# Side work of VectorE in the attention slots, split around the mask product

**Trace summary.** The page is one execution under the profiler, slowest core; times in us unless marked ns, Lnnn a source line. Parts: engine busy times, 40 slices in busy tenths (PEclk is TensorE's granted clock), DMA queues, the critical chain, the costliest instruction groups (busy, mean ns, idle before and its releaser), DMA issues.

```text
span 706.8 us, 15350 instructions; the slowest of 8 cores (704.5 to 706.8 us)
## 1 busy us (share of the span) xinstructions
PE 673.1 (95%) x5642; PEld 414.6 (59%) x5642; DVE 563.1 (80%) x1160; ACT 380.6 (54%) x740; POOL 297.0 (42%) x362
## 2 busy tenths in 40 slices
PE   0799999999999999999999999999998999999997
PEld 0675555665557656566565657574654555566663
DVE  4876977798868788888888878889998777777873
ACT  3643455526546786677677867666863313333321
POOL 4310232203311496979797989797700010111100
PEclk9999999999999999999999999999999999999999
DMA  8999698988796588889897989898998744444221
GB/s 189 159 187 191 203 224 181 227 170 170 131 156 207 100 148 151 187 194 195 190 196 169 197 169 193 144 192 165 232 220 177 197 149 119 120 149 124 102 75 60
DMA packets 207675, 118.57 MB, mean 168 GB/s; under 512 B 175184, under 2 KB 190416, under 8 KB 207600
## 3 DMA queue, kind: packets, MB, share of 16 engines
q1 hardware_dynamic: 191424, 102.64, 62.6%
q0 software_dynamic: 16176, 14.94, 16.3%
HBM read 57.01 MB, written 32.77 MB: 127 GB/s over the span
## 4 chain that ended last, share of the span: by engine, by line
PE 47%; DVE 21%; issue 9%; ACT 9%; DMA 6%; POOL 6%; SPq 1%; DVEq 0%; ACTq 0%; POOLq 0%
PE psum L1263 10%; PE psum L1235 10%; PE psum L1291 9%; ACT P L755 7%; PE psum L1322 6%; PE psum L1334 4%; PE psum L1312 4%; DMA PT<-P 3%; DVE psum L987 3%; DVE nmx L1095 2%; DMA lnfa<-lta 2%; DVE P L1103 2%; PE psum L1370 2%; POOL rt L360 2%; POOL qT L374 2%
## 5 line engine op out<-in xcount | busy, mean ns | idle before, releaser
L755 ACT ACTIVATE P<-psum,nmx 128x384 bf16<-128x384 f32 x272 | 135.7, 585 | 86.1 <-DVE nmx L1095 71.1
L292 POOL TENSOR_SCALAR mv<-mv 128x1 f32<-128x1 f32 x53 | 12.2, 230 | 313.3 <-DVE mv L878 236.1
L1095 DVE TENSOR_REDUCE nmx<-psum 128x2 f32<-128x768 f32 x136 | 123.0, 945 | 3.8 <-PE psum L1370 3.6
L356 POOL TENSOR_TENSOR rt<-raw,cosr 128x512 f16<-128x512 f16 x60 | 74.5, 1242 | 41.9 <-ACT raw L706 34.7
L1103 DVE TENSOR_TENSOR P<-P,masks 128x1024 bf16<-128x1024 bf16 x68 | 68.0, 1001 | 26.1 <-ACT P L755 25.8
L360 POOL TENSOR_TENSOR rt<-raw,sinr 128x512 f16<-128x512 f16 x60 | 76.7, 1278 | 0.0
L1235 PE MATMUL psum<-xka,wk 128*128 128x256 f16 (+1 forms) x576 | 63.4, 273 | 4.7 <-DVE xka L938 4.7
L1322 PE MATMUL psum<-l2f,wqk 128*128 128x256 f16 (+1 forms) x576 | 64.9, 268 | 1.5 <-DMA l2f<-ln 1.4
L706 ACT ACTIVATE raw<-psum,qkb_sb 128x256 f16<-128x256 f32 (+2 forms) x144 | 58.1, 483 | 13.2 <-PE psum L1322 12.0
L1334 PE MATMUL psum<-wo,atfm 128*128 128x512 f16 x272 | 64.4, 380 | 0.8 <-DMA atfm<-attm 0.8
L1312 PE MATMUL psum<-wqv,l2f 128*128 128x512 f16 x272 | 64.3, 380 | 0.0
(11 more groups left out here) (127 smaller groups left out, 1043.2 us busy)
## 6 DMA issues: line engine op xcount, KB each, us to landing
xa<-x SPq DMA_DIRECT2D x17, 512.0 KB, 10.1
x<-xa SPq DMA_DIRECT2D x17, 512.0 KB, 6.3
xp<-x SPq DMA_DIRECT2D x17, 512.0 KB, 4.2
x<-xp SPq DMA_DIRECT2D x17, 512.0 KB, 3.2
xc<-x SPq DMA_DIRECT2D x16, 512.0 KB, 5.3
out<-xc SPq DMA_DIRECT2D x15, 512.0 KB, 2.9
ln<-l2t SPq DMA_DIRECT2D x18, 256.0 KB, 10.1
wk<-wk POOLq DMA_DIRECT2D x4, 512.0 KB, 21.8
```

What stands on the lines that cost most here:

```text
L356: g.tensor_tensor(AP(rt[0], ofs, tok(1)), AP(src, ofs, tok(1)), AP(cosr, ofs, [[256, 128], [0, 2], [1, 128 * n]]), ALU.mult)._wait_ge(*emp ...
L755: a.activation(P[n % 2][:, 384 * j:384 * (j + 1)], pb[j][:, 0:384], AF.Exp, bias=nmx[:, i:i + 1])._wait_ge(S["rowmax"], 2 * n + j // 2 + 1 ...
L1095: v.tensor_reduce(nmx[:, 4 * (n % 2) + 2 * b:4 * (n % 2) + 2 * b + 2], AP(psum, 1024 * b, [[4096, 128], [512, 2], [1, 384]]), AX.X, ALU.ma ...
```

**Old kernel.**

- median of 3 runs: 710.61 us (708.2 to 711.38)
- the profiled execution, its own time: 708.32 us
- its span, first to last instruction of the slowest core (core 4): 706.8 us
- spans of the 8 cores: 704.5 to 706.8 us
- PE busy: 673.1 us, 95% of the span
- DVE busy: 563.1 us, 80%
- ACT busy: 380.6 us, 54%
- POOL busy: 297.0 us, 42%
- mask products (L1103): 68, of 1001 ns in the mean; DVE idle ahead of them 26.1 us
- maxima (L1095): 136, of 945 ns
- scalings of stage c (L934, L951): 281 and 279 ns each, with overlaps
- exponentials (L755): 272, of 585 ns; ACT idle ahead of them 86.1 us, 71.1 of it for maxima

**Computes.**

```python
x = hidden                                        # (4, 4096, 1024) float32
x = x + 0.5 * ffn(layernorm(x))                   # the same weights in both ffn
x = x + attn(layernorm(x))
x = x + 0.5 * ffn(layernorm(x))

def ffn(x):                                       # x_prev: x one token earlier, 0 for the first
    xr = mu_r * x + (1 - mu_r) * x_prev
    xk = mu_k * x + (1 - mu_k) * x_prev
    r = sigmoid(xr @ W_r.T)
    k = square(relu(xk @ W_k.T))
    return r * (k @ W_v.T)

def attn(x):                                      # 16 heads of 64, rope on q and k
    q, k, v = split(x @ Wqkv + bias)
    p = softmax(q @ k.T / 8 + mask)               # mask: |i - j| <= 128
    return (p @ v) @ Wo + bias
```

**Modification.** In a slot of attention the side work of DVE is cut in two parts, part 0 issued ahead of `window` and part 1 behind it. A new function `beside(p, s, part)` holds the table of slots and is called twice in each slot. `stats3`: the first bn_stats with its waits is part 0, the second and bn_aggr are part 1. `mix_d`: part 0 takes the copy of the column before, the waits and the subtraction of blocks 0 to 3, part 1 that of blocks 4 to 7. `mix_k` and `mix_r`: part 0 takes four scalings, part 1 four and the addition. Gates: the first is part 0, the second part 1. `add_k` is all part 0. `mix_d("c", 1)` in (8, 3) stays whole behind `window`. In p = 10 there is no `window`, so the parts stand one behind the other. Calls of `mix_d`, `mix_k`, `mix_r` from outside the slots pass no part and do what they did.

```diff
--- before.py
+++ after.py
@@ -877,15 +877,17 @@
             step(v.bn_stats(w[:, 6:12], x[:, 512:1024]))
             v.bn_aggr(m[:, 0:2], w)._wait_ge(S["dve"], own[0]).then_inc(S[f"stat_{st}"], 1)
 
-        def stats3(r):
+        def stats3(r, part):
             m, w, x = mv[:, r % 4, :], bn[:, r % 4, :], xp[(r + 1) % 2]
+            if part:
+                step(v.bn_stats(w[:, 6:12], x[:, 512:1024]))
+                v.bn_aggr(m[:, 0:2], w)._wait_ge(S["dve"], own[0]).then_inc(S["stat_c"], 1)
+                return
             if r > 4:
                 v.wait_ge(S["appl_c"], r - 4)
             else:
                 v.wait_ge(S["appl_a"], 18)
             step(v.bn_stats(w[:, 0:6], x[:, 0:512])._wait_ge(*emptied(("W", r, 1))))
-            step(v.bn_stats(w[:, 6:12], x[:, 512:1024]))
-            v.bn_aggr(m[:, 0:2], w)._wait_ge(S["dve"], own[0]).then_inc(S["stat_c"], 1)
 
         def stats2(r):
             rows = slice(96, 128) if r == 0 else slice(0, 128)
@@ -896,10 +898,13 @@
             step(v.bn_stats(w[:, 6:12], x[:, 512:1024]))
             v.bn_aggr(m[:, 0:2], w)._wait_ge(S["dve"], own[0]).then_inc(S["stat2"], 1)
 
-        def mix_d(st, p):
+        def mix_d(st, p, part=None):
             B = bufs[st]
             lf, xr = B["ln_fm"][place(st, p)], B["xr"][place(st, p)]
             lo = 96 if st == "a" and p == 0 else 0
+            if part == 1:
+                step(v.tensor_tensor(xr[:, 4:8, :], lf[:, 4:8, 16:272], lf[:, 4:8, 15:271], ALU.subtract))
+                return
             prev = AP(lf, 15 + lo, [[2176, 128], [272, 8], [1, 1]])
             if st == "a" and p == 0:
                 step(v.memset(prev, 0.0))
@@ -918,23 +923,27 @@
                 v.wait_ge(*full(("r" + st, p - 2, 1, 1)))
             elif st == "c":
                 v.wait_ge(*full(("K" if p == 1 else "Q", 8, 3)))
-            last = v.tensor_tensor(xr[:, :, lo:256], lf[:, :, 16 + lo:272], lf[:, :, 15 + lo:271], ALU.subtract)._wait_ge(S["dve"], own[0])
+            cs = slice(0, 8 if part is None else 4)
+            last = v.tensor_tensor(xr[:, cs, lo:256], lf[:, cs, 16 + lo:272], lf[:, cs, 15 + lo:271], ALU.subtract
+                                   )._wait_ge(S["dve"], own[0])
             if st == "c" and p == 1:
                 last.then_inc(S["diff"], 1)
             else:
                 step(last)
 
-        def mix_k(st, p):
+        def mix_k(st, p, part=None):
             B = bufs[st]
             lf, xr, xk = B["ln_fm"][place(st, p)], B["xr"][place(st, p)], B["xk"][place(st, p)]
-            if turns(st, p):
+            if turns(st, p) and part != 1:
                 v.wait_ge(*full(("k" + st, p - 2, 3)))
             lo = 96 if st == "a" and p == 0 else 0
-            for c in range(8):
+            for c in range(0 if part != 1 else 4, 8 if part != 0 else 4):
                 last = v.tensor_scalar(xk[:, c, lo:256], xr[:, c, lo:256], mu[:, 8 + c:9 + c], None, ALU.mult)
                 if c == 0:
                     last._wait_ge(S["dve"], own[0])
             step(last)
+            if part == 0:
+                return
             v.tensor_tensor(xk[:, :, lo:256], xk[:, :, lo:256], lf[:, :, 16 + lo:272], ALU.add)._wait_ge(S["dve"], own[0]).then_inc(S[f"mixk_{st}"], 1)
 
         def add_k(i):
@@ -943,13 +952,15 @@
             v.tensor_tensor(xk[:, own_half, :], xk[:, own_half, :], lf[:, own_half, 16:272], ALU.add
                             )._wait_ge(S["scaled"], i + 1).then_inc(S["mixk_c"] if i else S["left"], 1)
 
-        def mix_r(st, p):
+        def mix_r(st, p, part=None):
             B = bufs[st]
             lf, xr = B["ln_fm"][place(st, p)], B["xr"][place(st, p)]
             lo = 96 if st == "a" and p == 0 else 0
-            for c in range(8):
+            for c in range(0 if part != 1 else 4, 8 if part != 0 else 4):
                 last = v.tensor_scalar(xr[:, c, lo:256], xr[:, c, lo:256], mu[:, c:c + 1], None, ALU.mult)
             step(last)
+            if part == 0:
+                return
             v.tensor_tensor(xr[:, :, lo:256], xr[:, :, lo:256], lf[:, :, 16 + lo:272], ALU.add)._wait_ge(S["dve"], own[0]).then_inc(S[f"mixr_{st}"], 1)
 
         def square(st, p, u):
@@ -1147,6 +1158,27 @@
                             AP(psum, 2048, [[4096, 128], [65, 4], [1, 64]]),
                             AP(rz, 0, [[4, 128], [1, 4], [0, 64]]), ALU.mult)._wait_ge(S["dve"], own[0]).then_inc(S["ev4"], 1)
 
+        def beside(p, s, part):
+
+            if s in (1, 5):
+                r = 2 * p - 4 + s // 4
+                if 1 <= r <= EARLY:
+                    stats3(r, part)
+            if (p, s) == (8, 3) and part:
+                mix_d("c", 1)
+            if (p, s) in ((8, 5), (8, 6)) and not part:
+                add_k(s - 5)
+            if (p, s) in ((9, 1), (10, 0)):
+                mix_r("c", 1 if p == 9 else 2, part)
+            if (p, s) in ((9, 3), (10, 3)):
+                mix_d("c", p - 7, part)
+            if (p, s) in ((9, 5), (10, 4)):
+                mix_k("c", p - 7, part)
+            if (p, s) in ((9, 6), (9, 7), (10, 6), (10, 7)):
+                gate("c", p - 8, s - 6, part)
+            if (p, s) == (10, 5):
+                mix_r("c", 3, part)
+
         for p in range(11):
             for s in range(8):
                 for i, key in enumerate(b_units(p, s) or [None]):
@@ -1162,38 +1194,10 @@
                     maxima(*group(p, s))
                 if summed(p, s):
                     normalise(*summed(p, s))
+                beside(p, s, 0)
                 if group(p, s):
                     window(*group(p, s))
-                if s == 1 and 1 <= 2 * p - 4 <= EARLY:
-                    stats3(2 * p - 4)
-                if s == 5 and 1 <= 2 * p - 3 <= EARLY:
-                    stats3(2 * p - 3)
-                if (p, s) == (8, 3):
-                    mix_d("c", 1)
-                if (p, s) == (8, 5):
-                    add_k(0)
-                if (p, s) == (8, 6):
-                    add_k(1)
-                if (p, s) == (9, 1):
-                    mix_r("c", 1)
-                if (p, s) == (9, 3):
-                    mix_d("c", 2)
-                if (p, s) == (9, 5):
-                    mix_k("c", 2)
-                if (p, s) in ((9, 6), (9, 7)):
-                    gates("c", 1, s - 6)
-                if (p, s) == (10, 0):
-                    mix_r("c", 2)
-                if (p, s) == (10, 3):
-                    mix_d("c", 3)
-                if (p, s) == (10, 4):
-                    mix_k("c", 3)
-                if (p, s) == (10, 5):
-                    mix_r("c", 3)
-                if (p, s) == (10, 6):
-                    gates("c", 2, 0)
-                if (p, s) == (10, 7):
-                    gates("c", 2, 1)
+                beside(p, s, 1)
         for p in range(3, LAST + 1):
             if p > 3:
                 gates("c", p - 1, 1)
```

**Forecast.** PE was taken to bound the kernel nearly everywhere. Terms 2.1 - 0.5 + 2.4 = 4.0 us took the profiled 708.32 to 704.3, or 706.6 us against the median of 710.61; range 703.7 to 711.0.

**Effect.** The edit hardly moved the run time (-0.31%).

The changed kernel takes 707.34 us in the median against 709.89 of the kernel before beside it, ratio 0.9969 (95% interval 0.9958 to 0.998), and in a second comparison 0.9965 (0.9946 to 0.9984). By these ratios the gain is 2.2 to 2.5 us where 4.0 were forecast; the time forecast was 706.6.

The account below looks back on a forecast made before the run.

Parts of the forecast that it names:

- Statistics, 2.1: Tiles 1 to 7, 262 to 390 us: one bn_stats ahead of the mask product gains 2.1 us, bounds 1.2 and 3.2.
- the terms of tiles 1 and 2: Early statistics: idle or a wait for POOL takes one bn_stats, and PE's holds behind cover it; 0.60 us gained each.
- tiles 4 and 6: Early statistics: POOL's chain ends last, so earlier DVE only lengthens ACT's wait; 0.10 us for tile 4, 0 for tile 6.
- The add, 0.5 lost: add_k halves in (8,5), (8,6): mask product and SP's transpositions come later; 0.5 us lost, between 0 and 2.1.
- The median landing: Behind (8,6): attention rows issued about 505.2 land a median 3.5 us later, at 508.7, for the projection at 508.19.
- The end, 2.4: (9,5) to (9,7): split scalings and gates use idle ahead of mask products; 2.4 us gained, bounds 0.7 and 3.3.
- PE's new wait: Product near 547: PE still waits for the same gate, 0.2 to 1.9 us, where it waited 0.89.
- The clock: End part: if the new wait calls on the low clock, some 1.7 us are given back, leaving 0.7.
- Halves in (9,1) and (9,3), 0: Halves of about 0.8 us ahead of mask products that wait for nothing; no gain, transpositions behind them counted at 0.
- A: Rival: only part arrives, POOL's rope chain deciding from 290 to 400, low clock at the end; some 708.7 us, chance 0.32.
- B: Rival: mask product runs late in every side-work slot, reordering changes no sum; within 1 us of 710.6, chance 0.13.
- C: Rival: slower, SP's in-order queue waits for mask products delayed 7.2 us together; 713.3 us, chance 0.09.

Follow-up runs that it names:

- E2: Of the change only mix_k in (9,5) and the gates of (9,6) and (9,7) stay split, the rest whole; ratio 0.9956 to the kernel before.
- E8: Of the change only the gates in (9,6) and (9,7) stay split, mix_k and all ahead whole; last stretch 22.49 us, 1.84 less than before.
- E6: The change plus POOL's normalisation of even tiles ahead of its rope and add_k behind the mask product; 703.8 us, ratio 0.991 to the kernel before.
- E1: Of the change only the early tiles' statistics stay split, all else whole behind the mask product; (2,4) to (6,4) 0.8 us shorter than before.
- E3: The change with add_k in (8,5) and (8,6) behind the mask product again; by time not told apart from the change.
- E9: The change with only odd tiles' statistics split, even tiles' and add_k whole behind the mask product; (2,4) to (6,4) 0.6 us longer than before in the mean.

**Why the prediction was right and where it wasn't.**

**The time** lies in the range, 707.3 against 706.6; but the change is 0.3% and so "the same" by the bound of 0.5%, while the forecast stood at 0.6% faster. The gain was forecast 4.0, and 2.2 to 2.5 came. That the times lie closer than the gains is luck: the forecast starts from 710.61, a median of 3 runs, and over 20 runs the kernel before takes 709.89, 0.7 less.

**Statistics, 2.1: mis-sized, measured 0.9** (147.72 over the 40 cores of five runs with split statistics and POOL's old order, 148.64 over 32 with whole ones, standard error of the difference 0.2). The step that failed is the terms of tiles 1 and 2, 0.60 each, in which one core's rows stand for the kernel. I read core 4, the slowest by 0.2 us. There both holds were real and both went. But the other seven had no hold behind tile 1: slot (2,7) lasts 4.40 there and 5.01 on core 4, and DVE's idle ahead of the product is 0.16 there and 1.08 only on core 4. And at tile 2 the seven were where core 4 was only at tiles 4 and 6, behind POOL's norm (ACT waits 0.16 in all seven), so tile 2 is worth 0.07 in place of 0.60, with the product beside POOL as the second way in which its gain is lost. That core 4's attention part, 319.1, is no longer than the mean, 319.2, could have told that its two holds weren't what set the time. Taking each tile's slot and the next, over those 40 and 32 cores: even tiles 0.07, 0.11 and -0.07 (forecast 0.60, 0.10, 0), odd tiles 0.01, 0.44, 0.20 and 0.60 (forecast 0.60, 0.16, 0.32, 0.32). So for tiles 4 and 6 the reading held (DVE being earlier "only lengthens ACT's wait", 0.16 to 0.82), and it held for tile 2 too, which I had put elsewhere. These add up to 1.3; the 0.4 that is missing to 0.9 went in slots around them, 0.26 of it in (5,6). Tiles 3 and 7 brought more than the idle that they fill (0.32 on seven cores and on eight), against the rule that the gain is the smaller of the idle and 0.60; no run shows why.

**The add, 0.5 lost: right in place and mechanism**, 0.57 in the first profile and 0.3 a core over all. The mask product of (8,6) got no idle and 1.64, SP's issue of the attention rows came 1.4 later in the mean, and PE waited at the projection. (From 503.93 an issue 1.5 later is at 505.4 and not at the 505.2 of my sum, which makes 0.7 of the 0.5.) The median landing was the wrong thing to reckon with: PE waited 0.9 to 1.6 for the rows on 8 of 30 cores and under 0.25 on the rest.

**The end, 2.4: right in place and order**, 2.4 in the profile and 2.7 by E2. PE's new wait of 1.72 lies in the 0.2 to 1.9 forecast; its wait ahead of the product near 541, for which none was forecast, is 0.41. The clock, for which the lower bound gave back 1.7, stayed high on seven cores of eight, where before the product ran low (2.9 us and above) on seven; and where it fell it cost 0.5 (E8). So the clock gave something where I feared that it would take: before, from this product to the last one it is 6.27 us on core 6, the one at the full clock, and 6.68 in the mean of the seven others. Some 0.4 of E2's 2.7 is that by my estimate, and the reordering itself 2.3.

**Halves in (9,1) and (9,3), 0: right**, slots 4.60 and 5.41 with and without.

**The rivals.** A had the mechanism of the shortfall, but for the even tiles only, and its second half, the clock, didn't come (by its own terms half of the clock's price gives 2.25 and not 2.4). B falls with E2, E8 and the idle that went. C falls: late transpositions are lost at (9,0) alone. Re-made with what was measured: 0.9 - 0.3 + 2.6 (the last stretch is 24.57 over the 32 cores with whole gates and 21.95 in the change) = 3.2, less 0.3 more time between (6,4) and (9,0), so 2.9; 0.4 to 0.7 between that and the time are not placed.

By the Trainium skill, "SBUF — State Buffer", section "SBUF: two separate sides", the pair of ports that GpSimd shares with VectorE goes to whichever starts first, a GpSimd operation or a VectorE one with two SBUF inputs, for the whole instruction. The trace agrees: POOL's operation at 368.72 starts 0.02 behind a mask product, lasts 1.10 and not the 0.57 of the kernel E6, and ends 0.43 behind the product's end.

**What to carry to other kernels.**

Read a hold on every core before it becomes a term: it counts only if most cores show it or if the core that shows it is behind by as much. Where a step moved earlier hands over to an in-order queue, move its taker in that queue too, and ask which of two chains that join ends last after the move: here, in (2,4) to (6,4), each of the two edits alone was worth 0.9 and -0.3 us, both together 2.8. And an operation that others wait for (the mask product, and SP behind it) shouldn't be put behind one that nobody waits for unless it waits anyway.

**What the runs showed of the hardware that I had not expected.**

POOL's one-column operation (L293) lasts 0.57 us in every one of 56 executions in the attention part before, 1.1 in 11 of 56 in the change and in 15 of 56 in its second run, each time started within 0.03 us of a mask product, and 0.57 in all of E6: 0.5 us on the way to ACT that no count of elements shows. The low clock at PE's wait of 1.56 us came on seven cores of the kernel before and not on the eighth; the product is 1.0 to 1.7 us longer by it, and the way from there to the next product that waits for DVE 0.2 to 0.8, against 0.5 behind the shorter wait in E8. And the attention rows' transposition takes 3.5 us to landing in the median; the 4.8 at most of the earlier trace rows are of core 4 alone. Over the eight cores of that kernel it is 5.8 at most, and E1, E3 and E9 reach 6.8 and 6.9, in E3 6.4 on the core that waits at (9,0).
